# Attention scores as three products of high and low parts, and the projection moved ahead of the transposes

### What is the reference?

```python
q = jnp.einsum('qdh,bcd->bhcq', Q, x) * sq
k = jnp.einsum('qdh,bcd->bhcq', K, x) * sq
att = jnp.einsum('bhcq,bhCq->bhcC', q, k) / d_query     # x: 32 x 256 x 128
att = jnp.where(causal, att, -jnp.inf)
p = jax.nn.softmax(att, axis=-1)
y = jnp.einsum('bhcC,bhCv->bhcv', p, v)
z = jnp.einsum('dvh,bhcv->bcd', W, y) * (math.sqrt(d_embed / d_value) / num_heads)
x = layernorm(x + z)
x = layernorm(x + experts(x))                           # top 2 of 8
```

### What does the change do?

The copy of q and k now writes a rounded high part, `qk_hi` (ScalarE); VectorE subtracts it from `T` to give a low part, `qk_lo`, behind the maxima of its step. The scores are the sum in PSUM of three rounded products: high by high, low by high, high by low. On TensorE the projection stands ahead of the transposes; on ScalarE the copy of auxiliary results goes ahead of the copy of y, the copy of q and k goes ahead of the second half of the exponentials, and the small exponential of the routing behind it.

```diff
-    qk_sb = [sb(f"qk_sb{i}", [P, 2 * C]) for i in range(2)]
+    qk_hi = [sb(f"qk_hi{i}", [P, 2 * C], F32R) for i in range(2)]
+    qk_lo = [sb(f"qk_lo{i}", [P, 2 * C], F32R) for i in range(2)]
...
-            nc.scalar.activation(qk_sb[at.par(off)][:], T[:], ACT.Copy).then_inc(qk_ready, 1)
+            nc.scalar.activation(qk_hi[at.par(off)][:], T[:], ACT.Copy).then_inc(qk_hi_done, 1)
...
         def step(at):
             if at.has(-1):
                 exps(at, 0)
+            aux_copy(at)
+            if at.has(-5):
+                y_copy(at, -5)
+            if at.has(1):
+                qk_copy(at, 1)
+            if at.has(-1):
+                exps(at, 1)
             if at.has_route(CHOOSE + 2):
                 act.wait_ge(gap_ready, at.trip() + 1)
                 wait(act, entry_ready, at.trip())
                 nc.scalar.activation(egap[:], gap[:], ACT.Exp).then_inc(egap_ready, 1)
-            if at.has(-5):
-                y_copy(at, -5)
-            aux_copy(at)
-            if at.has(-1):
-                exps(at, 1)
-            if at.has(1):
-                qk_copy(at, 1)
...
+        def qk_low(at, off):                           # VectorE
+            n, j = at.pair(off), at.par(off)
+            dve.wait_ge(qk_hi_done, n + 1)
+            nc.vector.tensor_tensor(qk_lo[j][:], T[:], qk_hi[j][:].bitcast(F32), ALU.subtract).then_inc(qk_ready, 1)
...
+            if at.has(1):
+                qk_low(at, 1)
             if at.has(-3):
                 copy_pT(at, -3, 0)
...
+        qk_low(At(0, 0, True, False), 0)
         trips(dve, step, DRAIN)
...
+            terms = ((qk_hi, qk_hi), (qk_lo, qk_hi), (qk_hi, qk_lo))
             for (o, w), q0 in zip(PIECES, (P, 0)):
-                for h in range(2):
-                    rows = slice(h * HD, h * HD + HD)
-                    last = nc.tensor.matmul(S[j][:, h * BANK + o:h * BANK + o + w], qk_sb[j][rows, q0:q0 + P],
-                                            qk_sb[j][rows, C:C + w], start=True, stop=True)
+                for m, (q, k) in enumerate(terms):
+                    for h in range(2):
+                        rows = slice(h * HD, h * HD + HD)
+                        last = nc.tensor.matmul(S[j][:, h * BANK + o:h * BANK + o + w], q[j][rows, q0:q0 + P], k[j][rows, C:C + w],
+                                                start=(m == 0), stop=(m == len(terms) - 1))
...
             if at.has(0):
                 scores(at)
-            if at.has(-3):
-                transpose_p(at, -3)
             if at.has(1):
                 aux_gone(at)
                 project(at, 1)
+            if at.has(-3):
+                transpose_p(at, -3)
```

More of the change, by code:

```diff
@@ L170, in attention_phase @@
     qk_done = sem("qk_done")
+    qk_hi_done = sem("qk_hi_done")
     qk_ready = sem("qk_ready")
```

### What did one profiled run look like?

The page is one execution under the profiler, slowest core; times in us unless marked ns, Lnnn a source line. Parts: engine busy times, 40 slices in busy tenths (PEclk is TensorE's granted clock), DMA queues, the critical chain, the costliest instruction groups (busy, mean ns, idle before and its releaser), DMA issues. The chain is left out here.

```text
span 1571.8 us, 40511 instructions
## 1 busy us (share of the span) xinstructions
PE 1439.3 (92%) x11029; PEld 1171.1 (75%) x11029; DVE 906.4 (58%) x4038; ACT 903.9 (58%) x3149; POOL 1016.6 (65%) x1661
## 2 busy tenths in 40 slices
PE   6999999999999999999999999999729999999950
PEld 4777777777777777777777777777518888888840
DVE  4656666675666667576666766666324444434436
ACT  5876666667666666666666666666312323224427
POOL 6866575666657566665756666565547777777743
PEclk9999999999999999999999999999859999999985
DMA  7100000000000000000000000000026555441235
GB/s 228 32 18 12 10 11 10 11 11 21 11 10 11 10 11 11 21 11 10 11 10 11 11 21 11 10 8 8 8 74 188 188 187 187 165 128 53 53 130 210
DMA packets 69797, 84.27 MB, mean 54 GB/s; under 512 B 29760, under 2 KB 55488, under 8 KB 66464
## 3 DMA queue, kind: packets, MB, share of 16 engines
q1 hardware_dynamic: 55392, 60.00, 12.3%
q0 software_dynamic: 13120, 18.72, 4.3%
q10 hardware_dynamic: 1152, 4.19, 0.7%
HBM read 38.42 MB, written 18.23 MB: 36 GB/s over the span
## 5 line engine op out<-in xcount | busy, mean ns | idle before, releaser
L396 POOL TENSOR_TENSOR p_sb<-p_sb,rinv 128x256 f32<-128x256 f32 (+1 forms) x1024 | 485.4, 505 | 331.0 <-DVE rinv L556 330.0
L597 DVE CUSTOM_DVE_ANT_0 psS<-psS,mask 128x256 f32<-128x256 f32 (+1 forms) x1024 | 336.4, 390 | 274.9 <-issue 195.1
L506 ACT ACTIVATE p_sb<-psS,nmax 128x256 f32<-128x256 f32 (+1 forms) x1024 | 422.4, 426 | 5.0 <-DVE nmax L597 5.0
L563 DVE COPY pT_sb<-psPT 128x384 f32<-128x384 f32 x512 | 276.6, 546 | 5.9 <-PE psPT L777 5.8
L457 ACT ACTIVATE qk_sb<-psT 128x512 f32<-128x512 f32 x256 | 152.8, 597 | 219.5 <-PE psT L754 219.5
L766 PE MATMUL psS<-qk_sb 64*128 64x256 f32 (+1 forms) x2048 | 238.6, 351 | 5.5 <-ACT qk_sb L457 2.4
L766 PEld LDWEIGHTS psS<-qk_sb 64*128 64x128 f32 x2048 | 181.7, 187 | 78.9 <-ACT p_sb L506 35.6
L777 PE MATMUL psPT<-ident,p_sb 128*128 128x128 f32 x1536 | 226.9, 283 | 5.9 <-POOL p_sb L396 3.7
L798 PE MATMUL psYZ<-pT_sb,v_sb 128*64 128x256 f32 (+1 forms) x2048 | 224.3, 340 | 0.5 <-ACT yT_sb L478 0.5
L506 ACT ACTIVATION_READ_ACCUMULATOR p_sb<-psS,nmax 128x1 f32 x1024 | 218.7, 214 | 0.0
L777 PEld LDWEIGHTS psPT<-ident,p_sb 128*128 128x128 f32 x1536 | 164.7, 142 | 39.8 <-issue 9.1
(11 more groups left out here) (168 smaller groups left out, 2499.4 us busy)
## 6 DMA issues: line engine op xcount, KB each, us to landing
w_now<-f_up SPq DMA_DIRECT2D x25, 1024.0 KB
xT_raw<-in_xT SPq DMA_DIRECT2D x32, 128.0 KB, 2.3
x_res<-in_x SPq DMA_DIRECT2D x32, 128.0 KB, 2.2
w_raw<-in_w SPq DMA_DIRECT2D x16, 256.0 KB, 6.2
x<-x_cur SPq DMA_DIRECT2D x32, 128.0 KB, 1.9
x_all<-x SPq DMA_DIRECT2D x4, 1024.0 KB
ya<-y SPq DMA_DIRECT2D x8, 512.0 KB, 5.9
yb<-y SPq DMA_DIRECT2D x8, 512.0 KB, 5.9
```

Source lines behind the costliest of these rows:

```text
L396: last = nc.gpsimd.tensor_tensor(p[:, h, o:o + w], p[:, h, o:o + w], rinv[j][:, h, c:c + 1].to_broadcast([P, w]), ALU.mult)
L506: nc.scalar.activation(p_sb[at.par(-1, PB)][:, h * PH + o:h * PH + o + w], S[j][:, h * BANK + o:h * BANK + o + w], ACT.Exp, bias=nmax[j][: ...
L563: nc.vector.tensor_copy(pT_sb[at.par(off)][:, h * PH:h * PH + PH], PT[:, h * BANK:h * BANK + PH]).then_inc(pT_evac, 1)
L597: nc.vector.tensor_tensor_reduce(out=s_ap, in0=s_ap, in1=mask[:, 2 * P - w:], scale=1.0, scalar=3.0e38, op0=ALU.add, op1=ALU.min, accum_ou ...
```

### How fast was the old version?

| | |
|---|---|
| time, median of 3 runs | 1568.04 us (1566.02 to 1570.54) |
| profiled execution: time, span | 1573.57 us, 1571.8 us |
| TensorE matmul busy, whole span | 1439.3 us (92%) |
| VectorE, ScalarE, GpSimd busy | 906.4, 903.9, 1016.6 us |
| stretch 400 to 1140 us (attention): TensorE, VectorE, ScalarE, GpSimd busy | 715.8, 475.0, 480.1, 464.7 us of 740 |
| granted TensorE clock in that stretch | 0.99 |
| scores (L766), matmul busy | 238.6 us, 2048 instructions |
| copy of q and k (L457) | 256 of 597 ns |

### What was predicted before the run?

The prediction took TensorE to bound the attention stage. Its terms, -13 us for the scores, +10 for the wait for q and k and +13 for routing delays, sum to +10 us: 1578 us, range 1538 to 1640.

### Faster or slower?

The edit cost 4.8% of the run time.

The changed kernel takes 1641.99 us (median of 4 runs, 1640.02 to 1643.99); the kernel before took 1567.03 us beside it. The ratio is 1.0479, 95% interval 1.0449 to 1.0510: 75 us slower. The profiled execution has a span of 1638.6 us, 66.8 us more than before, at a mean granted clock of 0.963 (0.967 before).

A forecast was written before the change was run, and what follows sets the result against it.

The forecast's parts named there:

- TensorE sets the pace, and only its own time and its waits count: Attention stage: TensorE is busy 716 of 740 us between 400 and 1140 us, so nothing else counts.
- The scores get 0.05 us a step cheaper, 13 us: Scores on TensorE: twelve rounded products replace eight full-float instructions, about 0.05 us less a step, 13 us over 256 steps.
- The reordering hides nearly all of the subtraction, 0.04 us a step, 10 us: TensorE's wait for q and k: transposes and values behind the projection cover most of it, adding 0.04 us a step, 10 us.
- VectorE's routing delays the subtraction, 0.8 us in each of 16 turns, 13 us: VectorE's routing delays the subtraction in a few steps of every two batches: 0.8 us for each of 16, 13 us.
- The upper end of the range, 1640 us: Scores: if 128-column rounded products cost as much per column as full float, about 0.3 us more a step, 1640 us.

### Why the forecast of +10 us came out as +75 us

The main cause: the subtraction put VectorE into the chain from the projection to the next step of TensorE. The kernel took 1641.99 us against 1567.03 before; with the subtraction left out and everything else of the change in place, 1574.61 us against 1569.75 before. So the subtraction holds 4.5 of the 4.8%, about 70 us. Most of it is lost in the steps in which VectorE is late, above all at the jump of the loop.

- **TensorE sets the pace, and only its own time and its waits count: right.** In the attention stage its products had no listed wait (over 0.15 us) for the copy of q and k before; after, those for the subtraction came to 46 us. The forecast left out the clock: behind six of 13 jumps of the loop the granted clock fell to 0.5 for 3.4 us, which cost about 9 us, and no such stretch is in the attention loop of the kernel before.
- **The scores get 0.05 us a step cheaper, 13 us: right in direction, too large.** Two kernels that differ in the products alone took 1578.91 and 1574.61 us: 4.3 us, 0.02 a step. The scores take 0.84 us instead of 0.86. The forecast took 0.05 us as the spacing of weight loads from three of them within 0.29 us, a row that ends with the window of that view. In the changed kernel the pairs of 256-column products start 0.12 us apart, and six pairs, the narrow ones among them, need as long as four did in full float. The kernel before showed it too: the whole row of a step there has eight loads within 0.73 us, about 0.08 apart.

```profile
849.19 0.73 PEld L766 LDWEIGHTS psS<-qk_sb 64*128 64x128 f32 x8 [0.37 <-ACT p_sb L506]
```

- **The reordering hides nearly all of the subtraction, 0.04 us a step, 10 us: small in plain steps as forecast, wrong as the whole.** A plain step grew by 0.11 us, 3.31 without the subtraction to 3.42. The order alone cost 9 us (1578.91 us, ratio 1.0058), mostly because the projection, now right behind the scores, waits for ScalarE's copy of x1T (the transposed result of the layer norm, for the routing): the first step of each batch is 0.33 us longer. That term was not in the sum.
- **VectorE's routing delays the subtraction, 0.8 us in each of 16 turns, 13 us: the step that failed.** That VectorE's delays reach TensorE through the subtraction was right; the size was not. Measured from the end of the copy to the start of the subtraction, the delay is 3.6 us a turn instead of 0.8: 1.6 at the loop's jump, 1.3 in the two steps behind the routing, 0.7 in the two that begin with the residual. One turn of 16 steps grew by 4.56 us between the kernel without the subtraction and the change: 2.18 in the three steps around the jump (some 0.7 of it by the lower clock), 1.31 in the two behind the routing, 0.71 in the two that begin with the residual, 0.35 in three plain ones. The forecast priced the routing alone, without a row. It overlooked that VectorE stands still for over 2 us at each jump of the loop, which the trace of before shows as idle time of 2.51 us ahead of the first maximum of that step. It also overlooked that the residual waits for the copy of y, which the new order moves behind that of the V piece; with the copy of y put back ahead, the two residual steps fell from 4.47 and 4.45 to 4.12 us.
- **Why so much for 0.69 us of work.** In the kernel before, what VectorE made in a step was needed one step later, so its pauses at the jump were free up to 2.70 us. The subtraction is needed in the same step, and it stands behind four maxima (1.23 us at the jump shown) in VectorE's queue. At the jump TensorE then paid all of a pause but some 1.05 us: the step took 2.98 us plus the pause in each of 13 turns, and 4.03 us without the subtraction. An 8-column subtraction of 167 ns at the same place cost 1.1%, nearly all in the step at the jump; the full work, in the same form but with TensorE not waiting for it, 0.7%; full work with TensorE waiting, 4.5%. Neither place nor length alone explains it.
- **The upper end of the range, 1640 us, lies 2 us from the measured time by coincidence.** It stood for 128-column rounded products that cost as much per column as full float, and that is refuted: in the trace they start 0.06 and 0.11 us apart, and with all six of them in every step, but without the subtraction, the kernel ran in 1574.61 us.

The Trainium skill, in the page "Runtime: NRT & Kernel Launch", section "Instruction fetch mechanics", says that a taken branch whose target is outside the fetched window stalls until the target is fetched. The traces agree with such a stall: VectorE paused for 2.19 to 4.37 us at the 13 jumps before and 2.21 to 3.24 after, and for no more than 0.7 us in the turn by which the changed kernel enters the loop; when the loop's body was made twice as long, TensorE paused for up to 5.1 us. No run here shows that the pause is such a fetch.

### What carries over to other kernels?

Before work is moved to an idle engine, ask when its result is needed: an engine that is 58% busy can still be late, and what it makes with a step of slack is free where what it makes for the same step is not. List the steps in which that engine pauses (loop jumps, work done every few steps, waits at the head of its queue) and price the new wait there, not in the plain step. Moving the work earlier in the queue only helps if what it pushes back has slack: with the subtraction ahead of the maxima plain steps grew from 3.42 to 3.79 us. And look at the granted clock behind a new wait of TensorE, as it can cost time of its own.

### What did the runs show of the hardware beyond what was expected?

- A subtraction of 128 x 512 on VectorE took 690 ns with one operand in PSUM and 873 ns with both in SBUF, and in the second case GpSimd's scaling went from 506 to 534 ns and its indirect stores from 992 to 1055. The Trainium skill, in the page "SBUF — State Buffer", section "SBUF: two separate sides", says that a VectorE operation with two SBUF inputs and a GpSimd operation that reads SBUF exclude each other at a shared pair of ports; the longer times on both engines agree with that.
- Three rounded products over 64 rows took as long as one full-float product (0.84 against 0.86 us for both heads and both pieces).
- Doubling the loop's body moved the stall of the jump onto TensorE: 24.0 us in six jumps, where with the shorter body this list of waits has 0.9 us in all.
- The granted clock of TensorE fell to 0.5 (1.2 GHz) for 3.4 us behind six of 13 jumps, at which it had waited for 1.36 to 1.85 us; behind the other seven, with waits of 1.32 to 2.32 us, it did not.
